# Expert outputs kept in SBUF between the expert stage and the combining stage

## What was changed

The DRAM tensor `expert_outputs`, the tiles `ow` with their zero fill and the loads `load_outputs` go. In their place is one SBUF tile `outputs`, 128 rows x 32 x 192: row `64 * odd + expert`, and in it image `2 * duo + odd`. Each pair's output is written there from `pair_out` by four transfers (two experts, even and odd images), each from 32 partitions into one partition. TensorE waits for these once, ahead of the first group. Combining takes six matmuls for a duo instead of three, each with 64 rows and 192 columns, even images from rows 0 to 63 and odd ones from rows 64 to 127, into separate PSUM banks. VectorE adds both image tiles of a duo in one operation.

```diff
--- before.py
+++ after.py
@@ -94,7 +94,6 @@
     himg = nc.dram_tensor("residual_image", (B // GROUP, TILE, GROUP, 2, D), F32, kind="Internal").ap()
     htxt = nc.dram_tensor("residual_text", (B // GROUP, TXT, GROUP, D), F32, kind="Internal").ap()
     cscr = nc.dram_tensor("combine_weights", (B // GROUP, 2, NS, GROUP // 2, T), F32, kind="Internal").ap()
-    oscr = nc.dram_tensor("expert_outputs", (B, NS, D), F32, kind="Internal").ap()
 
     with ExitStack() as ctx:
         def sb(name, shape, dt=F32, c=ctx):
@@ -1349,15 +1348,14 @@
             BUFS, NGROUP = 4, B // GROUP
             DUO = GROUP // 2
             h_i, h_t = tiles("h_i", [TILE, GROUP, 2, D], BUFS), tiles("h_t", [TXT, GROUP, D], BUFS)
-            cw, ow = tiles("cw", [2 * NS, DUO, T], BUFS), tiles("ow", [2 * NS, DUO, 2, D], BUFS)
+            cw = tiles("cw", [2 * NS, DUO, T], BUFS)
+            outputs = tiles("outputs", [2 * NS, B // 2, D], 1)[0]
             in_sem, out_sem = sems("group_in", BUFS), sems("group_out", BUFS)
-            zeroed, mix_mm, summed = (work.enter_context(nc.semaphore(n)) for n in ("ow_zeroed", "mix_mm", "summed"))
+            mix_mm, summed = (work.enter_context(nc.semaphore(n)) for n in ("mix_mm", "summed"))
             block = work.enter_context(nc.Block())
 
             @block.sync
             def _(sp):
-                oscr_j = [oscr.rearrange("(k j) s d -> j k s d", j=2)[j] for j in range(2)]
-
                 def load_up(n):
                     p = n % PAIRS
                     sp.dma_start(w1[p][:, 0:2], fc1[2 * n:2 * n + 2, 0:128].rearrange("j p f -> p j f")).then_inc(w1_in[p], 16)
@@ -1367,7 +1365,10 @@
                 def store_pair(n):
                     sp.wait_ge(pair_ready, n + 1)
                     for j in range(2):
-                        sp.dma_start(oscr[:, 2 * n + j, :], pair_out[n % PAIRS][B * j:B * (j + 1)]).then_inc(o_out[n % PAIRS], 16)
+                        for odd in range(2):
+                            row = NS * odd + 2 * n + j
+                            sp.dma_start(outputs[row:row + 1], pair_out[n % PAIRS][B * j + odd:B * (j + 1):2]
+                                         ).then_inc(o_out[n % PAIRS], 16)
 
                 def load_group(g):
                     k = g % BUFS
@@ -1375,12 +1376,6 @@
                     sp.dma_start(h_t[k][:], htxt[g]).then_inc(in_sem[k], 16)
                     for j in range(2):
                         sp.dma_start(cw[k][NS * j:NS * (j + 1)], cscr[g, j]).then_inc(in_sem[k], 16)
-
-                def load_outputs(g):
-                    k = g % BUFS
-                    for j in range(2):
-                        sp.dma_start(ow[k][NS * j:NS * (j + 1), :, j, :], oscr_j[j][DUO * g:DUO * (g + 1)].rearrange(
-                            "k s d -> s k d")).then_inc(in_sem[k], 16)
 
                 for j in range(2):
                     sp.dma_start(hidden[0][NS * j:NS * (j + 1)], b1).then_inc(b1_in, 16)
@@ -1397,15 +1392,9 @@
                 for n in range(NPAIR - PAIRS, NPAIR):
                     store_pair(n)
 
-                for p in range(PAIRS):
-                    sp.wait_ge(o_out[p], 32 * (NPAIR // PAIRS))
-                sp.wait_ge(zeroed, 1)
-                for g in range(BUFS):
-                    load_outputs(g)
                 for g in range(BUFS, NGROUP):
                     sp.wait_ge(out_sem[g % BUFS], 48 * (g // BUFS))
                     load_group(g)
-                    load_outputs(g)
 
             @block.tensor
             def _(pe):
@@ -1467,15 +1456,21 @@
                         down(m - 2)
 
                 pe.wait_ge(pair_ready, NPAIR)
+                for p in range(PAIRS):
+                    pe.wait_ge(o_out[p], 64 * (NPAIR // PAIRS))
                 for g in range(NGROUP):
                     k = g % BUFS
-                    pe.wait_ge(in_sem[k], 96 * (g // BUFS + 1))
+                    pe.wait_ge(in_sem[k], 64 * (g // BUFS + 1))
                     for q in range(DUO):
-                        if DUO * g + q >= 2:
-                            pe.wait_ge(summed, DUO * g + q - 1)
+                        duo = DUO * g + q
+                        if duo >= 2:
+                            pe.wait_ge(summed, duo - 1)
                         for t, (t0, nt) in enumerate(TTILES):
-                            mm = pe.matmul(ps[0:nt, 3 * (q % 2) + t, 0:2 * D], cw[k][:, q, t0:t0 + nt],
-                                           ow[k][:, q].rearrange("p j d -> p (j d)"), start=True, stop=True)
+                            for odd in range(2):
+                                bank, col = 4 * (duo % 2) + 2 * (t // 2) + odd, D * (t % 2)
+                                rows = slice(NS * odd, NS * (odd + 1))
+                                mm = pe.matmul(ps[0:nt, bank, col:col + D], cw[k][rows, q, t0:t0 + nt], outputs[rows, duo, :],
+                                               start=True, stop=True)
                         mm.then_inc(mix_mm, 1)
 
             @block.scalar
@@ -1508,12 +1503,6 @@
                 for k in range(BUFS):
                     act.wait_ge(out_sem[k], 48 * (NGROUP // BUFS))
 
-            @block.gpsimd
-            def _(pool):
-                for k in range(BUFS):
-                    pool.memset(ow[k][:], 0.0)
-                pool.drain().then_inc(zeroed, 1)
-
             @block.vector
             def _(dve):
                 def turned_copy(n):
@@ -1526,7 +1515,7 @@
                 def take_out(n):
                     dve.wait_ge(down_mm, n + 1)
                     if n >= PAIRS:
-                        dve.wait_ge(o_out[n % PAIRS], 32 * (n // PAIRS))
+                        dve.wait_ge(o_out[n % PAIRS], 64 * (n // PAIRS))
                     dve.tensor_copy(pair_out[n % PAIRS][:], ps[:, 6 + n % 2, 0:D]).then_inc(pair_ready, 1)
 
                 for j in range(2):
@@ -1551,16 +1540,15 @@
 
                 for g in range(NGROUP):
                     k = g % BUFS
-                    dve.wait_ge(in_sem[k], 96 * (g // BUFS + 1))
+                    dve.wait_ge(in_sem[k], 64 * (g // BUFS + 1))
                     for q in range(DUO):
-                        dve.wait_ge(mix_mm, DUO * g + q + 1)
-                        sums = [ps[0:nt, 3 * (q % 2) + t, 0:2 * D].rearrange("p (j d) -> p j d", j=2)
-                                for t, (_, nt) in enumerate(TTILES)]
-                        for t in range(2):
-                            held_t = h_i[k][:, 2 * q:2 * q + 2, t]
-                            dve.tensor_tensor(held_t, sums[t], held_t, ALU.add)
+                        duo = DUO * g + q
+                        dve.wait_ge(mix_mm, duo + 1)
+                        bank = 4 * (duo % 2)
+                        held_i = h_i[k][:, 2 * q:2 * q + 2].rearrange("p k t d -> p k (t d)")
+                        dve.tensor_tensor(held_i, ps[0:TILE, bank:bank + 2, 0:2 * D], held_i, ALU.add)
                         held_t = h_t[k][:, 2 * q:2 * q + 2]
-                        dve.tensor_tensor(held_t, sums[2], held_t, ALU.add).then_inc(summed, 1)
+                        dve.tensor_tensor(held_t, ps[0:TXT, bank + 2:bank + 4, 0:D], held_t, ALU.add).then_inc(summed, 1)
 
 
 # ---- launch: one core; inputs and outputs as the reference has them ----
```

## The computation

```python
logits = jnp.einsum('sd,btd->bst', sl, tok)
dispatch_w = jax.nn.softmax(logits, axis=-1)
combine_w = jax.nn.softmax(logits, axis=-2)
y = jnp.einsum('btd,bst->bsd', xn, dispatch_w)
y = jnp.einsum('sio,bsi->bso', fc1_weight, y) + fc1_bias
y = jax.nn.gelu(y, approximate=False)
y = jnp.einsum('sio,bsi->bso', fc2_weight, y) + fc2_bias
out = jnp.einsum('bsd,bst->btd', y, combine_w)    # then h + out
```

## Where the time went without the edit

| | before |
|---|---|
| median of 3 runs | 2854.93 us |
| the profiled execution's own time | 2856.69 us |
| its span in the profile | 2854.9 us |
| TensorE busy | 2516.8 us (88%) |
| VectorE busy | 1854.3 us (65%) |
| ScalarE busy | 1396.8 us (49%) |
| GpSimd busy | 1018.3 us (36%) |
| DMA moved | 360.44 MB, mean 126 GB/s |

### Profiler output for the unedited kernel

How to read it: one execution, slowest core, us unless ns; L and a number is a source line. 1 busy time by engine, 2 the same in 40 slices (tenths; PEclk the granted TensorE clock), 3 DMA queues, 4 the chain that set the end, 5 groups by cost and what they waited for, 6 DMA issues and landing times. The chain is left out here.

```text
span 2854.9 us, 73690 instructions
## 1 busy us (share of the span) xinstructions
PE 2516.8 (88%) x25454; PEld 1889.6 (66%) x25454; DVE 1854.3 (65%) x8085; ACT 1396.8 (49%) x3057; POOL 1018.3 (36%) x1891
## 2 busy tenths in 40 slices
PE   5699999999999999999999999999999997699955
PEld 4577777777777777777777677777777775355522
DVE  4477777777777777777777677777777775211133
ACT  1355555555555555555565556555555553111100
POOL 4344444444444444444444444444444441000000
PEclk8899999999999999999999999999999997799978
DMA  4333333333333333333333333333333331799988
GB/s 109 89 100 104 101 102 102 104 102 102 99 102 104 102 102 101 103 102 103 103 103 102 97 94 104 96 102 100 101 100 103 103 85 39 228 308 313 303 246 284
DMA packets 387358, 360.44 MB, mean 126 GB/s; under 512 B 38888, under 2 KB 352329, under 8 KB 386986
## 3 DMA queue, kind: packets, MB, share of 16 engines
q1 hardware_dynamic: 349618, 297.57, 38.4%
q10 hardware_dynamic: 37368, 58.15, 6.6%
HBM read 194.45 MB, written 40.30 MB: 82 GB/s over the span
## 5 line engine op out<-in xcount | busy, mean ns | idle before, releaser
L1060 DVE CUSTOM_DVE_ANT_0 ps<-ps,late 128x325 f32<-128x325 f32 (+2 forms) x2304 | 745.6, 394 | 5.3 <-PE ps L526 4.9
L775 ACT ACTIVATE prob<-ps 128x590 f32<-128x590 f32 x768 | 485.6, 659 | 211.5 <-PE ps L552 191.1
L486 PE MATMUL ps<-window_w,xp 120*98 120x193 f32 x2048 | 449.9, 332 | 6.1 <-DMA xp<-sides 6.1
L526 PE MATMUL ps<-kst,qst 99*128 99x325 bf16 (+2 forms) x2304 | 330.9, 253 | 81.4 <-DVE negmax L1060 79.6
L526 PEld LDWEIGHTS ps<-kst,qst 99*128 99x128 bf16 (+1 forms) x2304 | 187.0, 105 | 255.7 <-DVE negmax L1060 208.4
L1060 DVE DVE_READ_ACCUMULATOR2_ANT negmax<- 128x1 f32 (+1 forms) x2304 | 312.2, 135 | 0.0
L486 PEld LDWEIGHTS ps<-window_w,xp 120*98 120x98 f32 x2048 | 294.1, 166 | 9.5 <-issue 7.3
L729 PE MATMUL ps<-xt,wqk 97*128 97x324 f32 (+1 forms) x768 | 254.7, 455 | 1.7 <-ACT xt L775 1.7
L566 PE MATMUL ps<-prob,vaug 128*32 128x324 f32 (+2 forms) x4608 | 240.6, 342 | 0.0
L1266 POOL TENSOR_TENSOR rot<-by 128x324 f32<-128x324 f32 x64 | 56.1, 877 | 512.4 <-DVE by L1166 512.4
L545 PE MATMUL ps<-qst,kst 128*128 128x127 bf16 x768 | 173.5, 226 | 45.8 <-ACT prob L775 26.5
(11 more groups left out here) (235 smaller groups left out, 5758.7 us busy)
## 6 DMA issues: line engine op xcount, KB each, us to landing
xw<-in_x_dram SPq DMA_DIRECT2D x384, 189.0 KB
qst<-part SPq DMA_DIRECT2D x768, 60.8 KB
w<-in_L_ffn_fc_weight_dram ACTq DMA_DIRECT2D x32, 1152.0 KB, 10.2
kst<-part SPq DMA_DIRECT2D x384, 81.0 KB
w<-in_L_ffn_fc_weight_dram SPq DMA_DIRECT2D x32, 768.0 KB, 8.4
h_held<-h_new SPq DMA_DIRECT2D x64, 288.0 KB, 4.0
kst<-part SPq DMA_DIRECT2D x768, 20.2 KB
w<-in_L_ffn_fc_weight_dram SPq DMA_DIRECT2D x64, 192.0 KB, 10.7
```

What stands on the lines that cost most here:

```text
L486: mm = pe.matmul(ps[0:TILE, BK7, half * (D + 1):(half + 1) * (D + 1)], xp[:, q, TILE * half:TILE * (half + 1)], window_w[:, q, :], start=( ...
L526: mm = pe.matmul(ps[0:nq, bk, col:col + keys], qst[i][0:MAX_ROW, h, q0:q0 + nq], kst[i][0:MAX_ROW, h, 0:keys], start=True, stop=True)
L775: return nc.scalar.activation(out_, in_, f, **kw)
L1060: last = dve.tensor_tensor_reduce(out=ps[0:nq, bk, col:col + keys], in0=ps[0:nq, bk, col:col + keys], in1=late[0:nq, gone:gone + keys], sc ...
```

## Forecast, written ahead of the run

The prediction took transfers to bound the last two stages, with TensorE also full in the expert stage. Savings of 3.3, 7.5 and 4 us less 1 us for store issues gave about -14 us: 2841 us, range 2825 to 2858.

## On the chip

Change in run time: +0.59%.

The changed kernel took 2882.3 us (median of 14 runs, 2864.43 to 2910.4), the kernel before 2862.86 us (14 runs, 2848.45 to 2884.66). The ratio is 1.0059, 95% interval 1.0033 to 1.0084, so it is slower by some 17 us (0.0059 x 2863). The ratio is that of the means without the run of 2910.4 us, which fell in a slower state; the medians of all runs lie 19 us apart. The forecast was 14 us faster.

A forecast was written before the change was run, and what follows sets the result against it.

The forecast's parts named there:

- the case that was given 0.84: Whole kernel: time within 1% of the kernel before, chance 0.84.
- What bounds the two stages: Expert stage: DMA (share 1.04) and TensorE both full; combining stage: DMA at 0.97 to 0.98, TensorE 13 to 14 of 20 us.
- What the stores cost: SP queue: 64 more store issues at some 0.6 us each, mostly in its slack, an estimated 1 us on the path.
- the strongest way to the other side: Expert stage: one-partition stores in four issues hold each of 32 pairs up by 1.5 us; end 34 us later, 2889 us.
- The read-back that goes: Ahead of combining: outputs' loads, issued at 2726.87 us before combining starts at 2730.15 us, leave the path, about 3.3 us.
- Fewer bytes: Combining: 12 groups' output loads, 2.4 MB together, no longer loaded while DMA is full, an estimated 7.5 us saved.
- overlapping matmuls: Combining, first and last group: two images' matmuls on separate rows and banks may overlap, an estimated 4 us saved.
- The sum: Whole kernel: -3.3 - 7.5 - 4 + 1, about -14 us.
- The three gains: Ahead of and in combining: read-back 3.3 us, fewer bytes 7.5 us and overlapping matmuls 4 us saved.

## Looking back

### Why the prediction was wrong

The main cause of the loss is the destination of the expert outputs: each transfer of 32 pieces of 768 B ends in a single SBUF partition, and while such stores pass, the weights' loads on the same DMA engines slow down. The loads bound the expert stage, so the stage (from the landing of its first weights to its last `down`) grew from 245.2 and 250.5 us in two profiles of the kernel before to 280.4 and 275.9 us in two of the kernel after, with the DMA engines full in both and moving 299 to 300 GB/s before and 266 to 268 after. With the same four transfers a pair sent over 32 partitions of a scratch tile each (combining then reads zeros) it took 253.7 us, with them sent to DRAM 244.0 us, and without them 242.8 us. TensorE's waits for weights in the stage went from 13.2 and 15.2 us to 37.4 and 37.3; the same matmuls also took it 246.5 and 241.9 us instead of 235.1 and 238.5, at a mean granted clock of 0.92 and 0.95 instead of 0.97 and 0.96. Between the means of each two, that is 23 us more waiting and 7 us more busy time, together the loss of 30 us.

The ratio of 1.0059 lies within 1%, the case that was given 0.84, but it came true by a loss where a gain was worked out, so that is luck: the forecast was 14 us faster in a range of 2825 to 2858 us, and the time is 17 us slower. It is outside the range as measured (2882.3 us), and also when 17 us are added to the 2854.93 us that the forecast started from.

Point by point:

- **What bounds the two stages.** The prediction had TensorE and the DMA engines both full in the expert stage, and the DMA engines in the combining stage. That held: in the expert stage the engines' share stayed at 1.00 to 1.03. It was read only as "full". The bytes that a full share moves fell all the same, from about 300 to 268 GB/s over the stage.
- **What the stores cost: the step that failed.** The prediction added 1 us for the stores, for 64 more issues at 0.6 us in SyncE's slack, and by giving the destination no term took it that writing to one partition of SBUF would cost the engines what writing to DRAM did. The issues were judged rightly in the stage: with four issues to DRAM it took 244.0 us. (They cost 4 us right behind it in one of two profiles.) The destination was not: it cost 30.3 us between the means of the two pairs of profiles, 0.95 us for each of 32 pairs (scatter of the stage between two profiles of one kernel: 4.5 and 5.3 us). It did so mainly in the weights' packets, which took 183 instead of 157 ns (3072 B) and 262 instead of 242 ns (4608 B), not in the stores' own. The prediction named just this, one partition for all pieces (with four issues for two) in the full stage, as the strongest way to the other side, at 1.5 us a pair; 0.95 us a pair was measured. It was kept out of the sum, where even half of that price would have turned the forecast round. Where a cost acts on a resource that is full all through a stage, and no row prices it, it belongs in the sum with a size, not only in the list of rivals.
- **The read-back that goes, 3.3 us.** The outputs no longer come back from DRAM ahead of combining, which was to save 3.3 us. From the last `down` to the first mixing matmul it was 16.8 and 10.8 us before, 10.8 and 18.1 us after. The loads of `ow`, the outputs' tiles, did go, but how long the last store takes to land behind the groups' loads scatters by more than they took, and the sixteen issues at the end can delay it. No gain can be seen.
- **Fewer bytes and overlapping matmuls, 7.5 and 4 us.** The first was for 2.4 MB of outputs that are no longer loaded while DMA is full, the second for two images' matmuls side by side. From the first mixing matmul to the end it was 124.8 and 128.2 us before, 113.0 and 113.7 us after: 13.1 us less where 11.5 were forecast. The rate stayed (309 to 329 against 302 to 324 GB/s in windows of 20 us with a DMA share of 0.97 or more), as the term for bytes supposed. TensorE's busy time for mixing fell from 88.8 us (59.1 + 29.7) to 66.3 us (43.6 + 22.7), with twice the matmuls of half the columns and at a lower granted clock (0.63 to 0.67 in those windows, against 0.81 to 0.89). The matmuls do overlap more: as recorded, with modelled ends, they add up to 180 us (256 of 482 ns, 128 of 443 ns) against 111 us before (128 of 593 ns, 64 of 550 ns). What each term brought was not told apart.
- **The sum.** Stage by stage, 30.3 us lost in the expert stage less 12.5 us gained from its end on (140.25 to 127.8 us, means of two) is 17.8 us; the timed ratio gives 17. The three gains were forecast at 14.8 us together and came to 12.5; that they agree so well is partly luck, as the read-back brought nothing that can be seen and the other two 13.1 us for 11.5. The loss that was forecast as 1 us was thirty.

The Trainium skill, "SBUF — State Buffer", section "Door 1: The DMA port swizzle", says that "DMA bandwidth depends on how many of the 16 SBUF ports your partitions reach", with groups of four neighbouring partitions on a port each. By it the four rows of `outputs` that a pair writes lie on two ports. The runs agree in direction: 32 partitions instead of one for each transfer gave the DMA engines back most of their rate (294 GB/s against 268, and 300 before the change). The same section puts a transfer of 1 MiB on partitions 0 to 3, one port, at 27.6 GB/s; by that figure, an estimate from the page, a pair's 98 kB over two ports would keep them taken for 1.8 us, against the 0.95 us that the stage lost. No run here tells a port from a partition: no destination of several partitions on one port was tried. Nor do they tell one partition as destination from a copy that crosses partitions: in both runs with spread destinations each piece stayed in the partition it came from. Nor do the runs show the mechanism inside the engines by which the loads' packets wait.

### What to carry to other kernels

A store that turns rows into one long row of SBUF is small in bytes (98 kB beside 2.4 MB of weights a pair here, 4%), but where transfers bound a stage it can slow everything that shares the DMA engines: price the destination, not only the bytes and the issues, and consider a destination over many partitions (some 5 us of stage over the kernel before's mean here, by two runs of 253.7 and 252.2 us that left the copies in their partitions) or DRAM, where it cost next to nothing in the stage but has to be read back. Read the DMA share and the GB/s together; a share of 1 at a lower rate was the sign of the conflict here. And when single executions scatter by more than the change moves (34 us in the untouched loop here), cut the span into stages and compare those.

### What the runs showed of the hardware that was not expected

- Stores to DRAM cost the weights' loads little: the stage took 244.0 us with them in four issues, 245.2 and 250.5 us in two, and 242.8 us without any. The same bytes into one SBUF partition a transfer cost 33 to 38 us against no stores (275.9 and 280.4 us).
- The packets that lost most time were those of the other transfers: within 0.02 us of a store's packet, weights took 61 to 62 ns per KB with one partition as the stores' destination, 49 with 32 or 64 partitions, 44 to 46 with DRAM.
- Reading 3 MB of outputs back in two transfers of 64 partitions each took 14.1 us median to landing for one, and 18 us from the first one's issue to the first mixing matmul.
